# A gated FFN on eight cores: the bias product of the second layer and the router product of the gathered rows stand at other places in TensorE's order

## The edit

In both stages the bias product goes ahead of the 20 constant products and so ahead of the gather, and opens the sum `ps_blk` there. The two router products go from behind the first layer to a place inside the second one, ahead of its last quarter. The second layer's first product follows the first layer's last. The gathered rows' accumulator `ps_xgT` moves from bank 7, which it shared with `ps_blk`, to bank 6. The products are the same ones in number and shape.

```diff
--- before.py
+++ after.py
@@ -1149,7 +1149,7 @@
 
         ps_h, ps_out, ps_scat = banks[0:4], banks[0:4], banks[4:6]
         ps_pos, ps_weight = banks[6][:, 0:T], banks[6][0:CAPACITY, 128:129]
-        ps_xgT, ps_blk = banks[7][:, 0:DK * CAPACITY], banks[7][0:CAPACITY, 256:256 + CO]
+        ps_xgT, ps_blk = banks[6][:, 256:256 + DK * CAPACITY], banks[7][0:CAPACITY, 256:256 + CO]
         QUARTER = FT // len(ps_h)
         TILES_A_BANK = 512 // CO
         ADDS = T // TILES_A_BANK
@@ -1282,6 +1282,7 @@
                 last = nc.tensor.matmul(ps_pos[:, t + 1:T], m.ones_b[:, :], chosen[:, t:t + 1].to_broadcast([P, n]),
                                         start=False, stop=t == T - 2)
             last.then_inc(pos_ready, 1)
+            nc.tensor.matmul(ps_blk, m.ones[:, :], m.b2[0:1, 0:CO], start=True, stop=False)
             keep_warm(WARM_FFN, banks[5])
             pe.wait_ge(router.normed, len(router.arrivals))
 
@@ -1300,11 +1301,11 @@
                         last = nc.tensor.matmul(ps_h[q][:, i * CAPACITY:(i + 1) * CAPACITY], m.w1[:, k, f * P:(f + 1) * P],
                                                 xgT[:, k, :], start=k == 0, stop=k == DK - 1)
                 last.then_inc(h_ready, 1)
-            for k in range(DK):
-                last = nc.tensor.matmul(ps_weight, xgT[:, k, :], m.wr_cols[:, k:k + 1], start=k == 0, stop=k == DK - 1)
-            last.then_inc(weights_gathered, 1)
-            nc.tensor.matmul(ps_blk, m.ones[:, :], m.b2[0:1, 0:CO], start=True, stop=False)
             for q in range(len(ps_h)):
+                if q == len(ps_h) - 1:
+                    for k in range(DK):
+                        last = nc.tensor.matmul(ps_weight, xgT[:, k, :], m.wr_cols[:, k:k + 1], start=k == 0, stop=k == DK - 1)
+                    last.then_inc(weights_gathered, 1)
                 pe.wait_ge(gelu_done, q + 1)
                 for i in range(QUARTER):
                     f = q * QUARTER + i
```

## The program it belongs to

```python
def _L0_ffn_ref(x, W_r, b_r, W1, b1, W2, b2, ...):      # x: (4, 1024, 256), already normed
    K = 64
    weights = jnp.einsum('bsd,do->bso', x, W_r).squeeze(-1) + b_r
    topk_vals, topk_idx = jax.lax.top_k(weights, K)
    threshold = topk_vals[:, -1]
    sel_mask = weights > threshold[:, None]
    xg = jnp.take_along_axis(x, topk_idx[..., None], axis=1)
    h = gelu(jnp.einsum('bkd,df->bkf', xg, W1) + b1)      # DFF = 1024
    blk = jnp.einsum('bkf,fd->bkd', h, W2) + b2
    gate = (topk_vals > threshold[:, None]).astype(x.dtype)
    wg = jnp.take_along_axis(weights, topk_idx, axis=1)
    vals = blk * (wg * gate)[..., None]
    processed = jnp.zeros_like(x).at[bidx, topk_idx].add(vals)
    return processed + x * (~sel_mask)[..., None].astype(x.dtype)
```

## Baseline

| | before |
|---|---|
| median of 3 runs | 416.0 us (415.5 to 418.46) |
| profiled execution, its own time | 403.87 us |
| profiled execution, span of the slowest core (core 3) | 402.2 us |
| spans of the eight cores | 397.8 to 402.2 us |
| TensorE busy, matmul | 371.6 us, 92% of the span |
| VectorE, ScalarE, GpSimd busy | 68%, 55%, 50% |

### Profiler output for the unedited kernel

One profiled execution on the slowest core, in us unless ns is written; L12 is line 12 of the kernel. 1 busy time (PEld: TensorE's weight loads), 2 busy tenths in 40 slices (PEclk: granted clock), 3 DMA queues, 4 the chain that ended last, 5 costly groups with the idle time before them and its releaser, 6 DMA issues. The chain is left out here.

```text
span 402.2 us, 6456 instructions; the slowest of 8 cores (397.8 to 402.2 us)
## 1 busy us (share of the span) xinstructions
PE 371.6 (92%) x2147; PEld 285.3 (71%) x2147; DVE 271.7 (68%) x651; ACT 219.8 (55%) x482; POOL 199.3 (50%) x202
## 2 busy tenths in 40 slices
PE   6788999999999999999999999999798989999794
PEld 6575777777768878777778677876575667666594
DVE  3786976578768669766678888727536966672921
ACT  1478685467755455854666655422337485870640
POOL 2255655556665455556567675722408376510500
PEclk9699999999999999999999999999979999999998
DMA  7994121000210000000000000630000000000001
GB/s 186 328 245 129 55 65 54 1 2 1 66 54 0 2 0 2 1 2 0 2 0 1 2 1 2 161 126 2 0 0 1 2 1 2 0 2 0 1 2 54
DMA packets 8626, 15.59 MB, mean 39 GB/s; under 512 B 2577, under 2 KB 6162, under 8 KB 8210
## 3 DMA queue, kind: packets, MB, share of 16 engines
q1 hardware_dynamic: 8594, 15.18, 12.9%
HBM read 14.65 MB, written 0.52 MB: 38 GB/s over the span
## 5 line engine op out<-in xcount | busy, mean ns | idle before, releaser
L849 POOL TENSOR_TENSOR swapped<-swapped,sin_sb 128x512 f32<-128x512 f32 x40 | 53.1, 1329 | 44.2 <-ACT swapped L737 44.0
L871 POOL TENSOR_TENSOR v_dec_lo<-v_dec,v_dec_hi 128x512 fp32r<-128x512 f32 x28 | 37.5, 1339 | 38.1 <-ACT v_dec_hi L772 38.1
L918 PE MATMUL proj<-xnT_hi,wkq_hi 128*128 128x512 f32 x74 | 43.5, 587 | 1.9 <-DVE xnT_lo L541 1.6
L861 POOL TENSOR_TENSOR q_dec<-qT,outer_sb 128x512 f32<-128x512 f32 x28 | 39.4, 1407 | 4.0 <-DVE qT L555 4.0
L736 ACT ACTIVATE swapped<-proj 64x512 f32<-64x512 f32 x37 | 22.1, 596 | 29.2 <-PE proj L918 29.2
L1762 POOL TENSOR_TENSOR probs_lo_c<-probs_c,probs_hi_c 128x512 fp32r<-128x512 f32 (+3 forms) x29 | 27.8, 975 | 18.5 <-ACT probs_hi_c L1805 18.3
L595 DVE TENSOR_TENSOR oT_lo<-ps_o,oT_hi 128x512 fp32r<-128x512 f32 x28 | 19.3, 689 | 25.2 <-ACT oT_hi L781 25.2
L761 ACT ACTIVATE v_dec<-v_rows,vdecay_sb 128x128 f32<-128x128 f32 x112 | 35.8, 392 | 0.2
L781 ACT ACTIVATE oT_hi<-ps_o 128x512 fp32r<-128x512 f32 x28 | 16.7, 596 | 34.8 <-PE ps_o L988 34.8
L985 PE MATMUL ps_o<-q_dec,state 128*128 128x128 f32 x224 | 30.2, 278 | 3.7 <-issue 3.0
L970 PE MATMUL ps_s<-qT,kT 128*128 128x512 f32 x64 | 33.2, 600 | 0.1
(11 more groups left out here) (308 smaller groups left out, 972.3 us busy)
## 6 DMA issues: line engine op xcount, KB each, us to landing
raw_kq<-in_wkq SPq DMA_DIRECT2D x4, 640.0 KB, 6.5
raw_wo<-in_wo SPq DMA_DIRECT2D x4, 512.0 KB, 3.8
w<-in_w SPq DMA_DIRECT2D x2, 1024.0 KB
x_sb<-in_x SPq DMA_DIRECT2D x4, 256.0 KB, 4.1
decay_sb<-in_decay SPq DMA_DIRECT2D x1, 1024.0 KB, 13.6
outer_sb<-in_outer SPq DMA_DIRECT2D x1, 1024.0 KB, 14.0
rope_c<-in_a_rope SPq DMA_DIRECT2D x1, 1024.0 KB, 7.9
sel_in_c<-in_a_sel SPq DMA_DIRECT2D x1, 768.0 KB, 7.7
```

Of the source, the lines that this page charges most:

```text
L849: nc.gpsimd.tensor_tensor(swapped[:, r % NSWAP, :], swapped[:, r % NSWAP, :], sin[:, f * HALF:(f + 1) * HALF], ALU.mult)\
L861: nc.gpsimd.tensor_tensor(q_dec[:, s % 2, :, :], qT[:, f, :, i * P:(i + 1) * P], outer[:, g * GROUP:(g + 1) * GROUP, :], ALU.mult).then_in ...
L871: nc.gpsimd.tensor_tensor(v_dec_lo[:, n % 2, :], v_dec[:, n % 2, :], v_dec_hi[:, n % 2, :].bitcast(F32), ALU.subtract)\
L918: last = nc.tensor.matmul(dst, lhs(k, a), rhs(k, b), start=i == 0, stop=i == len(PRODUCTS) - 1)
```

## Expected

TensorE was taken to bound both FFN stages. The bias saved between the layers and paid before the gather summed to -0.57 - 0.36 + 0.57 + 0.36 = 0 us, so 416.0 us was predicted, range 414.4 to 417.8.

## Timing with the edit

The edit cost 1.6% of the run time.

The changed kernel takes 1.0157 times the time of the kernel before, 95% interval 1.0121 to 1.0193: it is slower by 1.6%. Its median is 418.15 us (407.05 to 423.65) beside 415.15 us of before (400.83 to 418.46); both medians hold executions in which several cores of a die ran at a lower clock through long stretches, which the ratio leaves out. The profiled execution took 408.74 us, with a span of 407.0 us on its slowest core.

What follows compares the result with a forecast made beforehand.

Steps and rivals of the forecast that it cites:

- The bias product is paid in full ahead of the gather: Both stages, before the gather: TensorE does not wait for VectorE, so the gather slips by the bias's length, 0.57 and 0.36 us.
- What leaves the place between the layers: Between first and second layer: the bias goes, saving 0.57 us in stage a and 0.36 us in stage b.
- the sum is 0: Both stages: -0.57 - 0.36 saved between the layers, + 0.57 + 0.36 paid before the gather, within some 0.3 us.
- The router products' result is in time: Second layer: the last quarter's four records behind the router products take 0.47 us, about what ScalarE needs to take the weights.
- the strongest way to a slower kernel: Both stages and the attention behind stage a: bias paid in full (0.93 us), weights late, low clock held longer; 418.1 us.
- the cost of the bias product ahead of the gather: Before the gather: the bias delays it by its whole length, 0.57 us in stage a and 0.36 us in stage b.
- The worst case: Attention behind stage a: another 4 us at a granted TensorE clock of 0.70 cost 1.2 us; the time would be 418.1 us.

## Review

### Why the prediction was wrong

The forecast was no change, 416.0 us with a range of 414.4 to 417.8, and a chance of 0.03 for slower by over 1%. The kernel is slower by 1.6%, and its median is 418.15 us.

**The main cause.** The bias product in front of the 20 constant products makes TensorE's clock fall to half ahead of the gather of stage `a`, on some core in most executions: in five of seven a core ended at 404.6 to 407.0 us with a mean clock of 0.961 to 0.968, and in 40 executions of the kernel before none did. The fall costs the core 9.6 us (stage `a` took 25.81 us where it took 16.18 on a core at the full clock), and the kernel is as late as the slowest of its eight cores. In the changed kernel's trace the granted clock of core 2 was 0.50 from 256.1 to 276.5 us, and that core ended at 407.0 us where the seven others ended at 396.1 to 397.8. An unused bias product at this place in the kernel before, and nothing else, made it slower by 2.1% (ratio 1.0206, interval 1.0153 to 1.0259), with cores at 407 to 409 us. The bias product behind the constants instead of ahead of them, and all else as in the change, gave 0.9959 (0.9933 to 0.9985).

**What the clock reacted to.** At the start of stage `a` TensorE is idle for 0.81 us, then runs eight products of 1 to 8 columns; the constants follow and fill the time until the gather. The bias product moves them back by 0.64 us (they begin 1.36 us after the stage's start where it was 0.72). Ten constants instead of 20 in the kernel before, with no bias product in front, brought the same falls of 20.5 us (ratio 1.0464, interval 1.0120 to 1.0808); ten more constants, which delay the gather by 0.38 us where the bias product delays it by 0.47, brought none (1.0005). So the delay is not the cause, and a fall needs no product on a single row; what the kernels that fell share is less dense work right behind the idle start. On the seven cores that fell in stage `a` from the full clock in the traces, the fall came 2.0 to 2.5 us after the stage's start, ahead of the gather's start or at it. In the kernel before, all 20 constants have run by 2.0 us; in the changed kernel about half of them. That the order of bias product and constants matters was measured; that it matters for this reason is argued from these times.

**Why it costs so much there.** Once low, the clock stayed low through the gather and the first layer, whose products have 64 columns, and came back in the second layer, whose products have 256: 20.5 us on every core that fell in stage `a` by the gather's start. A fall beside the second layer is short: on core 0 of the kernel before it lasted 3.4 us, from 264.0 us. The row for 264 to 271 us of that core is

```profile
264.00:271.00 7.00, 6.76 (x31) 4.15 (x32) 0.48 (x1) 1.06 (x2) 0.00 (x0) 0.76 0.15 41
```

with a clock of 0.76 in it. The width of the products as the reason for the two lengths is argued, not shown.

**Why it was not seen on every core.** In three executions of the changed kernel it was core 2, core 6 and core 3; with the bias product in front alone, four of eight in one execution. The Trainium skill, in TensorE: Matmul & The Clock Gate, "What's actually happening", says that the window over which the gate judges is free-running and does not start with the kernel. The runs are consistent with that, as the same program fell on other cores each time; none of them shows the window itself. A fall that met only 3 of 24 cores met each of the three executions once, and so set the time of each.

**The steps of the forecast, one by one.**

- *The bias product is paid in full ahead of the gather, as TensorE does not wait for VectorE there.* Wrong in part. The constants begin 0.64 us later in stage `a`, but the gather only 0.47 us later (2.48 us behind the stage's start instead of 2.01). The forecast saw VectorE's one-hot table done 0.13 us before the constants and took it for no wait. But with 10 constants instead of 20 the gather starts at 2.01 us all the same, 0.14 us after the table is done in both kernels. So in the kernel before the table set the gather's start, and 0.17 us of the bias product was free.
- *What leaves the place between the layers is 0.57 and 0.36 us, and the sum is 0, within 0.3 us.* Nearly right at the full clock: stage `a` went from 16.39 to 16.18 us and stage `b` from 14.55 to 14.34, a gain of 0.4 us, most of which is what was free ahead of the two gathers.
- *The router products' result is in time inside the second layer.* Right: on core 0 ScalarE had taken the weights at 266.73 us and needed them at 267.45. That move alone measured 0.9976 (0.9952 to 1.0000), more than its 0.09 us in each stage. Part of the gain may be the clock again. The profiled executions show short falls of 3.4 us that begin at 262 to 267 us only in kernels with both the router products and a bias product between the layers (2 of 8 cores before, 2 of 8 with the unused bias product, 4 of 8 with 30 constants, 1 of 8 with 10). Those of the change, of the router move alone and of the bias product behind the constants show none on 24 cores, and the bias product in front alone none on the 4 cores that did not fall earlier.
- *The range, and the strongest way to a slower kernel.* Here the prediction failed. The term that failed is the cost of the bias product ahead of the gather: it was put at the product's own 0.57 us, at the full clock. The worst case did name the clock, but put the fall in the attention behind stage `a`, at 4 us with a granted 0.70 and 1.2 us of cost. That figure is the mean of a stretch which the fall covered only in part; on core 3 of the kernel before the clock was 0.50 from 289.6 to 296.4 us:

```profile
290.00:294.00 4.00, 4.00 (x20) 3.90 (x19) 1.84 (x6) 0.00 (x0) 0.00 (x0) 0.50 0.00 0
```

So the fall that was already there was 6.8 us long. The forecast took the 20 constant products for filler whose place does not matter. They keep the clock up, and the step did not ask what stood in their place once they were moved back: 0.64 us of products on a single row, right behind 0.81 us of idle time. What the sum lacked was 9.6 us on the slowest core.

### What to carry to other kernels

Products on constants that keep TensorE's clock up belong right behind the idle time that they make up for; work with few rows or few columns goes behind them. A sum over the chain at one clock is only half of the estimate where the stretch that moves lies next to idle time: ask as well what follows at half clock if it falls there, and how long until work that brings the clock back, and take the slowest of the cores. And look at every core's span, not only at the slowest's trace: here seven of eight cores of the profiled execution ended earlier than the median core before, and the kernel was slower.

### What was not expected of the hardware

- A product of 0.64 us on a single row cost the core that fell 9.6 us. On core 2 of the changed kernel the clock fell although TensorE was recorded as busy from 254.4 us, the end of its 0.81 us of idle time, to the fall at 256.1.
- A busy TensorE did not bring the clock back. Between 256 and 271 us core 2 shows PE busy 15.0 of 15.0 us at 0.50.
- The number of constants made a sharp difference: with 30 or 20 of them, and no bias product in front, 0 of 152 cores of the kernel before and of its variant with 30 ended at 403 us or later in the executions compared, with 10 of them 14 of 16.
